# Causal masks of a Taylor-feature attention in pieces of 256 elements on GpSimd

### Which function is being tuned?

```python
x = x + 0.5 * ffn(layernorm(x))     # 128 -> 512 -> 128, with 3 gated LoRA experts at each layer
x = x + attn(layernorm(x))
x = x + 0.5 * ffn(layernorm(x))

# attn: 16 heads, 16 features for q and k, 8 for v
qf, kf = taylor_exp(q), taylor_exp(k)               # [1, x/2, (x (x) x)/(4*sqrt 2)]
A = jnp.tril(jnp.einsum('bhnd,bhmd->bhnm', qf, kf))
y = jnp.einsum('bhnm,bhme->bhne', A, v)
z = 1.0 / (jnp.einsum('bhld,bhld->bhl', qf, jnp.cumsum(kf, axis=2)) + 1e-12)
out = (y * z[..., None]) @ Wo
```

### Which lines change?

Each mask becomes two or four `affine_select` of two blocks each (256 elements in a partition). The last of them counts on the semaphore, as the whole mask did. The order of the masks, what they wait for and what waits for them stay the same.

```diff
-            e.affine_select(out=g, in_=g, compare_op=ALU.is_ge, fill=0.0, base=0, pattern=[[0, blocks], [1, P]],
-                            channel_multiplier=-1).then_inc(self.masked, 1)
+            for k in range(0, blocks, 2):
+                last = e.affine_select(out=g[:, k:k + 2, :], in_=g[:, k:k + 2, :], compare_op=ALU.is_ge, fill=0.0, base=0,
+                                       pattern=[[0, 2], [1, P]], channel_multiplier=-1)
+            last.then_inc(self.masked, 1)
```

### What did one profiled run look like?

The page is one execution under the profiler, slowest core; times in us unless marked ns, Lnnn a source line. Parts: engine busy times, 40 slices in busy tenths (PEclk is TensorE's granted clock), DMA queues, the critical chain, the costliest instruction groups (busy, mean ns, idle before and its releaser), DMA issues.

```text
span 89.0 us, 2613 instructions; the slowest of 8 cores (88.5 to 89.0 us)
## 1 busy us (share of the span) xinstructions
PE 77.7 (87%) x1053; PEld 56.4 (63%) x1053; DVE 72.2 (81%) x257; ACT 61.5 (69%) x120; POOL 34.1 (38%) x62
## 2 busy tenths in 40 slices
PE   4967989999998683999999999989999999999920
PEld 1335766987985342665585667465669899889610
DVE  4468997999999978998991779869778999879960
ACT  6376689666765979888989999895452864257410
POOL 4540416003332256859585493958500311000030
PEclk9999999999999999999999999999999999999985
DMA  1899200000000000000000000000000000000032
GB/s 31 157 224 305 79 4 7 0 0 0 0 11 0 0 0 0 0 11 0 0 7 0 0 0 7 0 7 4 0 0 7 0 0 0 0 7 0 0 135 101
DMA packets 1964, 2.46 MB, mean 28 GB/s; under 512 B 224, under 2 KB 1600, under 8 KB 1952
## 3 DMA queue, kind: packets, MB, share of 16 engines
q1 hardware_dynamic: 1952, 2.29, 9.4%
HBM read 1.77 MB, written 0.52 MB: 26 GB/s over the span
## 4 chain that ended last, share of the span: by engine, by line
PE 50%; DVE 33%; DMA 6%; SPq 3%; POOL 2%; issue 2%
PE ps L531 30%; PE ps L299 16%; DMA x_sb<-inputs 6%; DVE hl L249 5%; DVE xn_sb L100 5%; DVE ff_zg L238 2%; DVE ff_zs_sb L239 2%; DVE ff_zs_sb L242 2%; DVE ql L441 2%; PE ps L303 1%; PE ps L322 1%; POOL ff_rs L119 1%; DVE ff_ze L230 1%; DVE ff_lg L218 1%; PE ps L535 1%
## 5 line engine op out<-in xcount | busy, mean ns | idle before, releaser
L499 ACT ACTIVATE G<-ps 128x1024 f32<-128x1024 f32 x16 | 15.9, 1033 | 1.9 <-PE ps L531 1.9
L119 POOL TENSOR_TENSOR ff_rs<-ff_ve,neg_half 128x2 f32<-128x2 f32 x8 | 6.1, 760 | 18.6 <-DVE ff_ve L92 18.6
L521 POOL TENSOR_SCALAR_AFFINE_SELECT G<-G 128x512 f32<-128x512 f32 x16 | 9.9, 634 | 4.7 <-ACT G L499 4.7
L290 POOL TENSOR_TENSOR x_sb<-x_sb,y_sb 128x256 f32<-128x256 f32 x5 | 3.6, 724 | 21.1 <-ACT y_sb L278 21.1
L275 ACT ACTIVATE hh<-ps 128x512 f16<-128x512 f32 x16 | 9.3, 599 | 2.3 <-PE ps L299 2.0
L249 DVE SCALAR_TENSOR_TENSOR hl<-ps,hh 128x512 f16<-128x512 f32 x16 | 10.6, 684 | 0.2
L299 PE MATMUL ps<-w2h,hh 128*128 128x155 f16 x64 | 10.1, 231 | 0.0
L531 PE MATMUL ps<-G,vf 128*32 128x256 f32 x128 | 10.1, 385 | 0.0
L299 PE MATMUL ps<-w2l,hh 128*128 128x155 f16 x64 | 10.1, 231 | 0.0
L521 POOL TENSOR_SCALAR_AFFINE_SELECT G_last<-G_last 128x1024 f32<-128x1024 f32 x8 | 8.7, 1092 | 1.2 <-ACT G_last L499 1.1
L499 ACT ACTIVATE G_last<-ps 128x1024 f32<-128x1024 f32 x8 | 7.8, 1036 | 1.0 <-PE ps L531 0.9
(11 more groups left out here) (135 smaller groups left out, 218.3 us busy)
## 6 DMA issues: line engine op xcount, KB each, us to landing
x_sb<-inputs SPq DMA_DIRECT2D x4, 128.0 KB, 3.6
out_x<-x_sb SPq DMA_DIRECT2D x4, 128.0 KB, 1.9
aw_in<-inputs SPq DMA_DIRECT2D x1, 384.0 KB, 5.2
second_in<-inputs SPq DMA_DIRECT2D x1, 320.0 KB, 5.4
stack_in<-inputs SPq DMA_DIRECT2D x1, 192.0 KB, 4.6
first_in<-inputs SPq DMA_DIRECT2D x1, 144.0 KB, 3.2
first_in<-inputs SPq DMA_DIRECT2D x1, 128.0 KB, 4.4
stack_in<-inputs SPq DMA_DIRECT2D x1, 48.0 KB, 4.8
```

The costliest lines, as they stand in the source:

```text
L119: e.tensor_tensor(self.rs[:, s, :], self.ve[:, s, :], self.m.neg_half[:, :], ALU.pow).then_inc(self.rstd, 1)
L290: e.tensor_tensor(xs, xs, self.y_sb[:, s, :], ALU.add).then_inc(self.done_pool, 1)
L499: e.activation(self.squared(b, part, pair), self.score_pair(b, part, pair), ACT.Square, bias=1.0, scale=0.25 / (WS * WS)).then_inc(self.sq ...
L521: e.affine_select(out=g, in_=g, compare_op=ALU.is_ge, fill=0.0, base=0, pattern=[[0, blocks], [1, P]], channel_multiplier=-1).then_inc(sel ...
```

### How long did it take before?

| | |
|---|---|
| median of 3 runs | 90.98 us (90.67 to 91.05) |
| the profiled execution | 90.67 us, span 89.0 us on the slowest core (88.5 to 89.0) |
| TensorE matmul busy | 77.7 us, 87% |
| VectorE busy | 72.2 us, 81% |
| ScalarE busy | 61.5 us, 69% |
| GpSimd busy | 34.1 us, 38% |
| masks of `G`, 128x512 | 16 of 634 ns, 9.9 us |
| masks of `G_last`, 128x1024 | 8 of 1092 ns, 8.7 us |
| granted TensorE clock | 0.984 of full speed on that core |

### What was predicted before the run?

TensorE and ScalarE, feeding each other, were taken as nearly full from 34 to 64 us. Terms -0.35 - 0.4 + 0.15 + 0.15 + 0.45 summed to 0.0 us: 91.0 us, between 90.2 and 91.8 in 8 of 10 cases.

### What happened to the run time?

New time over old: 0.9918, so faster.

| | before | all masks cut |
|---|---|---|
| median | 91.02 us (90.67 to 91.12) | 90.23 us (90.19 to 90.35) |
| ratio | | 0.9918, 95% interval 0.9895 to 0.9941 |
| GpSimd busy | 34.1 us | 39.1 us |
| VectorE busy | 72.2 us | 71.0 us |

A forecast was written before the change was run, and what follows sets the result against it.

The forecast's parts named there:

- Both halves of the reasoning: VectorE's normalised tiles, freed from waiting for masks, let TensorE start sooner; the cut masks run longer and delay products.
- Masks of 512 and 1024 elements get 0.14 and 0.42 us longer: On GpSimd, a 512 mask grows to 0.73 us, a 1024 mask to 1.46, all 24 by 5.6 us.
- What the growth costs, 0.75 us: TensorE's products behind longer masks: 0.15 us at each of two 512 masks, 0.45 at the tenth mask.
- the tenth mask: It ends 0.70 us later, at 47.13 us; its products follow some 0.2 us behind, so 0.45 us are lost.
- the two terms of 0.15 us: TensorE already waits for two masks of 512, so their growth costs about 0.15 us each.
- The later waits: Waits for masks after the tenth have slack enough for most of the growth; no loss booked.
- What the freed tiles give, 0.75 us (0.35 early, 0.4 late): Tiles slip in after at most one piece, so TensorE waits less: 0.35 us in attention, 0.4 in the second feed-forward network.
- The early part: First attention transpose: some 0.65 us freed, 0.35 kept, since ScalarE is squaring there until 35.8 us.
- The late part: Second feed-forward network: 0.4 us kept of 1.0 us that TensorE waited for tiles.
- The strongest way to another side, 1.2 us less, 89.8 us,: ScalarE's short gaps absorb mask delays, three blocked tiles come free in full; faster by over 0.5% had chance 0.30.

### Why was the prediction wrong?

The forecast was 91.0 us, no change, between 90.2 and 91.8. The kernel took 90.23 us against 91.02: at the low end of that range, and moved where no move was forecast.

**The main cause.** Before the change, three pairs of layer-norm tiles on VectorE waited for whole masks on GpSimd: they took 1.44, 1.38 and 1.22 us, where a pair with no mask beside it takes 0.59. In pieces of 256 elements the masks let the tiles through, and the pairs take 0.76, 0.96 and 0.73 us. TensorE's transposes stand right behind these tiles. With only the six masks beside the pairs cut, the kernel took 0.9869 of the time before; with only the 18 others cut it took 1.0082. With no mask cut, but the first long mask made to wait until its pair was done, that pair took 0.60 us and the kernel 0.9961. Both halves of the reasoning were right in kind: freed tiles gain, longer masks cost. The Trainium skill, in "SBUF — State Buffer", section "Who interferes with whom", says that a `tensor_scalar` on VectorE can enter a mode that uses both of its port pairs, one of which it shares with GpSimd, and that whichever instruction issues first keeps that pair for its whole length while the other blocks fully. The trace agrees on the block: the mask kept its length (1.10 us beside the tile, 1.10 with the tile moved out of its way) and the tile grew to 1181 ns. Beside the second and third pair the mask had started first (56.23 and 61.08 us against 56.60 and 61.16); at the first pair the starts (34.01 and 34.02 us) are too close to tell. No run here changed which ports the tile uses, so the port as the reason is the page's and was not tested.

**Masks of 512 and 1024 elements get 0.14 and 0.42 us longer: right.** Two pieces take 0.76 us (0.64 whole) and four take 1.48 us (1.09 whole), so 0.12 and 0.39 us more. All masks together grew by 5.2 us of busy time, 5.6 forecast.

**What the growth costs, 0.75 us: near in sum, wrong in place.** The forecast had 0.15 us for each of two products with v said to wait for a mask, 0.45 us at the tenth mask, and no loss later. Against the kernel with only the six useful masks cut, that with all of them cut is 0.25, 0.25, 0.13 and 0.06 us longer in the four stretches: 0.69 us. That this comes near 0.75 is partly luck, since the forecast worked it out for the tiles as they were, blocked; there, with only the 18 other masks cut, the growth lengthened the stretches by 0.37 us. The idle times of 0.21 and 0.42 us that the profile before put down to the fifth and sixth mask hardly grew with them: with only the 18 others cut, these masks ended 0.15 and 0.14 us later, counted from the first blocked pair, and their products started 0.00 and 0.03 us later. A wait of the matmuls for the fifth mask, 0.17 us, appeared only where the masks were longer and the freed tiles had moved everything else forward. So the two terms of 0.15 us rested on a wait that was not the limit. At the tenth mask the delay of the mask was right (0.65 us, 0.70 forecast), but its product followed 0.05 us behind it and not 0.2, and lost 0.25 us. The later waits, judged slack, took 0.19 us.

**What the freed tiles give, 0.75 us (0.35 early, 0.4 late): this step failed.** They gave 1.37 us. The early part was halved on the argument that ScalarE, busy with squares until 35.8 us, would hold it back. Moving just the first mask behind its tiles made that stretch 0.55 us shorter, not 0.35. ScalarE's copy of the transposed tile was indeed held (0.08 us sooner with all masks cut), but its next square, which had waited 0.39 us for TensorE, started 0.59 us sooner.

The late part, with its five masks cut alone, is worth 0.81 us by the sum of the stretches (39.28 us against 40.09), not 0.4. The forecast took 40% of 1.0 us of TensorE's idle time in front of transposes. Only 0.54 us of that stood in front of the two blocked pairs; the rest, 0.45 us, is a wait at 7.3 us, ahead of all masks, and stayed. And the idle time was less than the gain: with the five late masks cut, the starts of the transposes moved 0.42 and 0.41 us closer to the matmul before them. Idle time is counted from that matmul's modelled end, and a matmul that need not wait starts before it (at 58.22 us, with that end at 58.38).

Together the freed tiles are worth 1.37 us (the kernel with only the six useful masks cut, 38.72 us against 40.09, so after those six masks' own growth), the 0.69 us of growth comes off, and 0.68 us is left; the medians say 0.79. The size of the growth is less sure than its sign: it is 0.69 us by the stretches of the profiled executions, but the medians with six and with all masks cut (90.01 and 90.23 us) differ by 0.2 us, and their ratios to the kernel before (0.9869 and 0.9918) by 0.4 us.

**The strongest way to another side, 1.2 us less, 89.8 us,** had all blocked tiles come free in full and ScalarE's idle gaps absorb the delays of the masks. The first half is near to what happened: with only the six useful masks cut, the gain was 1.2 us (90.01 us). The second half did not happen: with all masks cut their growth took part of it back.

### What carries over to other kernels?

Look for an instruction whose maximum is far above its median in the same form, and lay it against the other engine's timeline: a blocked instruction shows as busy, not idle, so VectorE's own waits do not name it. Cut or move only the long instruction that stands beside it: six masks of 24 gave 1.2 us, all 24 gave 0.8, and one wait on a semaphore gave about 0.45 with nothing cut. Look where in the program a summed wait stands before it is booked: here 0.45 of 1.0 us lay far from the change. Before cutting a gain down because another engine is busy, see whether that engine idles right after; and before booking a cost on a short idle time "released by" something, see whether that something's delay can move it.

### What did the runs show of the hardware?

- VectorE's blocked tile and GpSimd's mask did not share their time. The tile took the whole loss (336 to 1181 ns) and the mask none (1.10 us beside a tile, 1.10 with the tile gone). The three blocked pairs ended 0.07 to 0.09 us behind the end of a mask. A free tile takes 0.34 us, so not all of its own time lay behind that end. A tile got in between two pieces that follow each other without a gap, at no visible price: four pieces took 1.49 us beside a pair of tiles and 1.48 us without one.
- An `affine_select` on 128 partitions of f32 took 0.41, 0.64 and 1.09 us for 256, 512 and 1024 elements, and 0.36 us from start to start for 256-element pieces (1.48 us for four, less the overlap).
- A mask that ended 0.15 us later, where the trace shows TensorE's weight load released by it after 0.21 us of idle time, delayed nothing; the same mask delayed its product once the work around it ran 0.5 us earlier.
- TensorE's idle time in front of a matmul can understate what its wait costs: 0.27 us shown in front of each of two transposes, 0.42 and 0.41 us regained from start to start.
